# Second cross attention: maxima in row halves, two-bank slots, three score banks, one accumulator bank

## The edit

The products for the maxima take two query tiles at once: rows 0 to 63 hold the high parts of one tile's queries and of the keys, rows 64 to 127 the same for the next tile. The high part of the keys is therefore also kept in the upper rows of a small buffer, `k_up`. A ring slot is now two banks. One reduction takes the maxima of both tiles. Q, T and Y become one item each. The scores use three single banks in place of two pairs, with one exponential for each half of the queries, and the accumulator has one bank, which ScalarE copies out at the end of each head.

```diff
-                for n in range(NCH * NTOK):
-                    steps[4 + n * 45 // (NCH * NTOK)][post if n % 2 else mid] += [("M", order[n // NTOK], n % NTOK)]
+                for n in range(NCH * NTOK // 2):
+                    steps[4 + n * 45 // (NCH * NTOK // 2)][mid] += [("M", order[n // 4], n % 4)]
...
+        k_up = s.sb("k_up", [P, 3, BANK], F32R)
...
-        sc = s.ps("sc", [P, 4, BANK])
-        acc = s.ps("acc", [P, 2, BANK])
-        ring = s.ps("ring", [P, 2, BANK])
+        sc = s.ps("sc", [P, 3, BANK])
+        acc = s.ps("acc", [P, BANK])
+        ring = s.ps("ring", [P, 2, 2, BANK])
... TensorE, item M
-                        last = pe.matmul(ring[:, b, 0:width], q_hh[:, nxt, t * P:(t + 1) * P],
-                                         k_hl[:, lo:lo + width], start=True, stop=True)
+                        pe.matmul(ring[:, b, 0, 0:width], q_hh[0:GROUP, nxt, 2 * t * P:(2 * t + 1) * P],
+                                  k_hl[0:GROUP, lo:lo + width], start=True, stop=True)
+                        last = pe.matmul(ring[:, b, 1, 0:width], q_hh[GROUP:P, nxt, (2 * t + 1) * P:(2 * t + 2) * P],
+                                         k_up[GROUP:P, n % 3, 0:width], start=True, stop=True)
... TensorE, scores
-                        if j >= 2 or part is not head_0:
-                            pe.wait_ge(S["exp_done"], at_.heads(NT, j - 1))
                         for h in range(2):
-                            to = sc[0:size, 2 * ((e + j) % 2) + h, :]
+                            n = 2 * j + h
+                            if n >= 3 or part is not head_0:
+                                pe.wait_ge(S["exp_done"], at_.heads(2 * NT, n - 2))
+                            to = sc[0:size, n % 3, :]
                             pe.matmul(to, k_hl[:, lo:lo + size], q_hh[:, e, cols(h)], start=True, stop=False)
... TensorE, before the first weighing of a head
-                            pe.wait_ge(S["o_done"], at_.heads(1, 1 if at_.head == 0 else 0))
+                            if at_.head:
+                                pe.wait_ge(S["acc_free"], at_.heads(1, 0))
... ScalarE, item K
-                            act.activation(k_hl[:, lo:lo + width], ring[:, b, 0:width], ACT.Copy)\
+                            act.activation(k_up[GROUP:P, order.index(c) % 3, 0:width], ring[GROUP:P, b, 0, 0:width],
+                                           ACT.Copy)
+                            act.activation(k_hl[0:GROUP, lo:lo + width], ring[0:GROUP, b, 0, 0:width], ACT.Copy)\
                                .then_inc(S["hi_done"], 1)
... ScalarE, exponentials and the copy of the accumulator
-                        act.activation(p_full[0:size, j % 3, :].rearrange("p (a b) -> p a b", a=2),
-                                       sc[0:size, x:x + 2, :], ACT.Exp, scale=GROUP ** -0.5).then_inc(S["exp_done"], 1)
+                        for h in range(2):
+                            n = 2 * j + h
+                            act.wait_ge(S["s_ps"], at_.heads(2 * NT, n + 1))
+                            act.activation(p_full[0:size, j % 3, cols(h)], sc[0:size, n % 3, :], ACT.Exp,
+                                           scale=GROUP ** -0.5).then_inc(S["exp_done"], 1)
+                    if part.ends and j == 0:
+                        act.wait_ge(S["pv_done"], at_.heads(NT, 0))
+                        act.wait_ge(S["o_done"], at_.heads(1, 0))
+                        act.activation(o_raw[:], acc[:], ACT.Copy).then_inc(S["acc_free"], 1)
... VectorE, item M
-                            ins = dve.tensor_reduce(part[:, t, c:c + 1], ring[:, b, 0:chunks[c][1]], AX.X, ALU.max)
+                            ins = dve.tensor_reduce(part[:, 2 * t:2 * t + 2, c], ring[:, b, :, 0:chunks[c][1]], AX.X,
+                                                    ALU.max)
```

More of the change, by code:

```diff
@@ L779, in __init__ @@
                 steps[last + 1][post] += [("U", 0, 0)]
-                steps[last + 4][post] += [("Y", 0, 0), ("Y", 1, 0)]
+                steps[last + 4][post] += [("Y", 0, 0)]
             if fills and sums:
                 steps[0][pre] += [("Q", 0, 0)]
-                steps[1][pre] += [("Q", 1, 0)]
                 for n, c in enumerate(order):
                     steps[(2, 4)[n] if c >= OWN else PER * c + 5][pre] += [("K", c, 0)]
-                for n in range(NCH * NTOK):
-                    steps[4 + n * 45 // (NCH * NTOK)][post if n % 2 else mid] += [("M", order[n // NTOK], n % NTOK)]
-                steps[NT - 2][post] += [("T", 0, 0), ("T", 1, 0)]
+                for n in range(NCH * NTOK // 2):
+                    steps[4 + n * 45 // (NCH * NTOK // 2)][mid] += [("M", order[n // 4], n % 4)]
+                steps[NT - 2][post] += [("T", 0, 0)]
             elif fills:
-                steps[0][pre] += [("Q", 0, 0), ("Q", 1, 0)]
+                steps[0][pre] += [("Q", 0, 0)]
                 for n, c in enumerate(order):
                     steps[n + 1][pre] += [("K", c, 0)]
-                    steps[n + 2][mid] += [("M", c, t) for t in range(NTOK)]
-                steps[NCH + 2][mid] += [("T", 0, 0), ("T", 1, 0)]
+                    steps[n + 2][mid] += [("M", c, m) for m in range(NTOK // 2)]
+                steps[NCH + 2][mid] += [("T", 0, 0)]
             for v in values:
@@ L925, in _ @@
                 fetch(w_qk[:, 1, :], "L1_xattn_wqk", i * 2 + 3, S["w_odd"])
-                sp.wait_ge(S["y_sum"], i * 4 + 3)
+                sp.wait_ge(S["y_sum"], i * 2 + 2)
                 fetch(w_o[:, 0, :], "L1_xattn_wo2", i * 2 + 2, S["wo_even"])
-                sp.wait_ge(S["y_sum"], i * 4 + 5)
+                sp.wait_ge(S["y_sum"], i * 2 + 3)
                 fetch(w_o[:, 1, :], "L1_xattn_wo2", i * 2 + 3, S["wo_odd"])
@@ L945, in item @@
                     if kind == "Q":
-                        if c == 0:
-                            pe.wait_ge(S["w_odd" if nxt else "w_even"], at(at_.i, 16, 16 * ((at_.head + 1) // 2 + 1)))
-                        last = pe.matmul(ring[:, b, :], w_qk[:, nxt, 0:P], g.xT[:, cols(c)], start=True, stop=True)
+                        pe.wait_ge(S["w_odd" if nxt else "w_even"], at(at_.i, 16, 16 * ((at_.head + 1) // 2 + 1)))
+                        for h in range(2):
+                            last = pe.matmul(ring[:, b, h, :], w_qk[:, nxt, 0:P], g.xT[:, cols(h)], start=True, stop=True)
                     elif kind == "K":
@@ L952, in item @@
                             pe.wait_ge(S["ctx_loaded"], 16 * (order.index(c) + 1))
-                        last = pe.matmul(ring[:, b, 0:width], w_qk[:, nxt, P:2 * P], ctxT[:, lo:lo + width],
+                        last = pe.matmul(ring[:, b, 0, 0:width], w_qk[:, nxt, P:2 * P], ctxT[:, lo:lo + width],
                                          start=True, stop=True)
@@ L961, in item @@
                             lo, size = tiles[tile]
-                            last = pe.matmul(ring[0:size, b, m * P:(m + 1) * P], ctxT[:, lo:lo + size], w_v[:],
+                            last = pe.matmul(ring[0:size, b, 0, m * P:(m + 1) * P], ctxT[:, lo:lo + size], w_v[:],
                                              start=True, stop=True, skip_group_check=True)
@@ L966, in item @@
                         lo = key_at(nxt, lo)
+                        n = order.index(c)
                         if t == 0:
-                            pe.wait_ge(S["ring_free"], at_.free_through(part.place["K", c, 0]))
-                        last = pe.matmul(ring[:, b, 0:width], q_hh[:, nxt, t * P:(t + 1) * P],
-                                         k_hl[:, lo:lo + width], start=True, stop=True)
-                    elif kind == "T":
[L972 to L976, removed]
+                            pe.wait_ge(S["hi_done"], at_.heads(NCH + 1, NCH + 1 + n + 2))
+                        pe.matmul(ring[:, b, 0, 0:width], q_hh[0:GROUP, nxt, 2 * t * P:(2 * t + 1) * P],
+                                  k_hl[0:GROUP, lo:lo + width], start=True, stop=True)
+                        last = pe.matmul(ring[:, b, 1, 0:width], q_hh[GROUP:P, nxt, (2 * t + 1) * P:(2 * t + 2) * P],
+                                         k_up[GROUP:P, n % 3, 0:width], start=True, stop=True)
+                    elif kind == "T":
+                        pe.wait_ge(S["top_done"], at_.heads(1, 2))
+                        for m in range(NTOK):
+                            last = pe.matmul(ring[:, b, m // 4, m % 4 * P:(m % 4 + 1) * P],
+                                             top[:, m:m + 1].to_broadcast([P, P]), g.ident[:],
                                              start=True, stop=True, skip_group_check=True)
@@ L980, in item @@
                         for h in range(2):
-                            last = pe.matmul(ring[h * GROUP:(h + 1) * GROUP, b, :], ones[:], p_sum[:, prev, cols(h)],
+                            last = pe.matmul(ring[h * GROUP:(h + 1) * GROUP, b, 0, :], ones[:], p_sum[:, prev, cols(h)],
                                              start=True, stop=True, skip_group_check=True)
```

(70 more changed lines are left out.)

7 lines of the change are left out of this document (4 added, 3 removed).

## The computation

```python
def _L1_xattn_ref(x, context, Wq, Wk, Wv, Wo, bo):
    B, N, D_MODEL, H, DH = (2, 256, 128, 16, 64)
    SCALE = DH ** (-0.5)
    q = (x @ Wq).reshape(b, n, H, DH)
    k = (context @ Wk * SCALE).reshape(b, m, H, DH)
    v = (context @ Wv).reshape(b, m, H, DH)
    scores = jnp.einsum('bihd,bjhd->bhij', q, k)
    attn = jax.nn.softmax(scores, axis=-1)
    out = jnp.einsum('bhij,bjhd->bihd', attn, v)
    return out.reshape(b, n, H * DH) @ Wo + bo
```

## The kernel as it stood

| | |
|---|---|
| median of three runs | 5687.55 us (5675.58 to 6871.01) |
| the profiled execution, its own time | 5667.91 us |
| its span in the profile | 5666.0 us |
| TensorE busy over the span | 4788.4 us (85%) |
| VectorE busy | 3876.3 us (68%) |
| ScalarE busy | 2427.2 us (43%) |

### One profiled run, no edit

How to read it: one execution, slowest core, us unless ns; L and a number is a source line. 1 busy time by engine, 2 the same in 40 slices (tenths; PEclk the granted TensorE clock), 3 DMA queues, 4 the chain that set the end, 5 groups by cost and what they waited for, 6 DMA issues and landing times. The chain is left out here.

```text
span 5666.0 us, 68542 instructions
## 1 busy us (share of the span) xinstructions
PE 4788.4 (85%) x21823; PEld 2337.5 (41%) x21823; DVE 3876.3 (68%) x5106; ACT 2427.2 (43%) x3376; POOL 865.6 (15%) x798
## 2 busy tenths in 40 slices
PE   6889677777776767689799999999999999999993
PEld 2333343434343434333344444444444444444441
DVE  3666564646463647456478888888888888888865
ACT  1445454636363636224334444444444444444441
POOL 0000453535352635100100000000000000000000
PEclk6888798989898989867789999999999999999996
DMA  0000000000000000000000000000000000000000
GB/s 18 1 2 0 31 12 10 12 9 12 10 2 19 1 20 1 3 7 1 27 2 2 1 4 2 3 3 3 2 1 3 3 3 3 3 2 1 1 1 8
DMA packets 18027, 34.97 MB, mean 6 GB/s; under 512 B 3418, under 2 KB 12250, under 8 KB 16746
## 3 DMA queue, kind: packets, MB, share of 16 engines
q1 hardware_dynamic: 17642, 30.22, 1.7%
HBM read 29.69 MB, written 0.52 MB: 5 GB/s over the span
## 5 line engine op out<-in xcount | busy, mean ns | idle before, releaser
L1137 DVE TENSOR_REDUCE xat_part<-xat_ring 128x1 f32<-128x512 f32 (+1 forms) x1664 | 1086.5, 668 | 260.1 <-PE xat_ring L969 241.3
L1080 ACT ACTIVATE xat_p_full<-xat_sc 128x1024 f32<-128x1024 f32 (+1 forms) x816 | 835.3, 1024 | 963.4 <-PE xat_sc L1015 959.9
L1167 DVE TENSOR_TENSOR xat_p_sum<-xat_p_sum,xat_p_full 128x1024 f32<-128x1024 f32 x768 | 936.2, 1219 | 43.3 <-ACT xat_p_full L1080 35.6
L996 PE MATMUL xat_acc<-xat_p_full,xat_v 128*64 128x512 f32 (+1 forms) x3264 | 883.4, 620 | 1.5 <-ACT xat_p_full L1080 1.5
L969 PE MATMUL xat_ring<-xat_k_hl,xat_q_hh 128*128 128x512 f32 (+1 forms) x1664 | 717.5, 447 | 53.9 <-DVE xat_k_hl L1134 18.4
L1014 PE MATMUL xat_sc<-xat_q_hh,xat_k_hl 128*128 128x512 f32 (+1 forms) x1632 | 750.5, 460 | 0.0
L1015 PE MATMUL xat_sc<-xat_q_lm,xat_k_h 128*128 128x512 f32 (+1 forms) x1632 | 649.3, 398 | 0.0
L969 PEld LDWEIGHTS xat_ring<-xat_k_hl,xat_q_hh 128*128 128x128 f32 x1664 | 313.6, 190 | 709.2 <-issue 335.0
L1420 PE MATMUL loc_pr<-loc_w_qkv,loc_xs 128*128 128x512 f32 x576 | 359.0, 757 | 102.2 <-DVE loc_cosd L1688 56.4
L1833 POOL PARTITION_ALL_REDUCE quant_top<-quant_part x5 | 1.8, 356 | 2840.6 <-DVE quant_part L1856 2840.6
L1641 POOL TENSOR_TENSOR loc_weights_n<-loc_probs,loc_rinv 128x512 f32<-128x512 f32 (+1 forms) x384 | 303.4, 811 | 453.3 <-DVE loc_rinv L1737 304.3
(11 more groups left out here) (389 smaller groups left out, 6732.7 us busy)
## 6 DMA issues: line engine op xcount, KB each, us to landing
loc_w_qkv<-in_L_ffn_w SPq DMA_DIRECT2D x6, 1536.0 KB, 7.3
loc_w_o<-in_L_ffn_wo SPq DMA_DIRECT2D x6, 512.0 KB, 3.3
xat_ctxT<-in_ctxT SPq DMA_DIRECT2D x12, 256.0 KB, 2.7
xat_w_qk<-in_L_xattn_wqk SPq DMA_DIRECT2D x16, 128.0 KB, 2.4
loc_w<-in_L_ffn_w SPq DMA_DIRECT2D x6, 341.0 KB, 3.0
loc_w<-in_L_ffn_w SPq DMA_DIRECT2D x6, 192.0 KB, 2.4
loc_rope<-in_rope SPq DMA_DIRECT2D x1, 1024.0 KB
xat_w_o<-in_L_xattn_wo SPq DMA_DIRECT2D x16, 64.0 KB, 1.9
```

What stands on the lines that cost most here:

```text
L996: last = pe.matmul(acc[h * GROUP:(h + 1) * GROUP, e, :], v[0:size, t, e * GROUP:(e + 1) * GROUP], p_full[0:size, t % 3, cols(h)], start=(t ...
L1080: act.activation(p_full[0:size, j % 3, :].rearrange("p (a b) -> p a b", a=2), sc[0:size, x:x + 2, :], ACT.Exp, scale=GROUP ** -0.5).then_i ...
L1137: ins = dve.tensor_reduce(part[:, t, c:c + 1], ring[:, b, 0:chunks[c][1]], AX.X, ALU.max)
L1167: dve.tensor_tensor(p_sum[:, e, :], first_in, p_full[:, (j - 1) % 3, :], ALU.add)\
```

## Timing with the edit

The kernel now needs 2.8% less time.

| | before | after |
|---|---|---|
| median of four runs | 5689.44 us | 5528.31 us (5513.86 to 5536.31) |
| ratio, 95% interval | | 0.9722 [0.969, 0.9754] |
| the profiled execution, its own time | 5667.91 us | 5513.86 us |
| its span in the profile | 5666.0 us | 5512.1 us |
| one head, from reciprocal to reciprocal | 163.5 us | 153.7 us |

The change made the kernel 2.8% faster. (One execution of before, 6871.01 us, was a slow one and is left out of the ratio.)

A forecast was written before the change was run, and what follows sets the result against it. TensorE was taken as the bound at 156 us per head; with 136 left, VectorE at 131 and mutual waits, 150 per head was expected, 13.5 less. Over 15 heads, 200 us off 5687.55 gave 5490 us, range 5400 to 5620.

The forecast's parts named there:

- About 20 us per head leave TensorE: Maxima products on TensorE: 52 pairs on overlapping row halves replace 104 products, cutting its 156 us per head to 136.
- VectorE's load: Maxima reductions on VectorE: 52 of 1024 elements at 1219 ns replace 104 of 668 ns, leaving 131 us per head.
- Two engines alternate and each waits for the other: TensorE at about 136 us and VectorE at 131 still wait for each other, so a head takes 150 us.
- the longer key copy: VectorE waits for the longer copy of each key chunk, 13 times half a microsecond, 7 us per head.
- The strongest way to the other side: Row halves do not overlap, TensorE keeps 156 us; score banks and boundary copy add 4 us per head: 5750 us.

## Looking back

### Why the prediction was right, and which of its terms were not

The time, 5528.31 us, lies in the range of 5400 to 5620 us around the 5490 us that were forecast, and the kernel is faster by 2.8% where 3.5% was forecast. That the sum came out so near is luck in good part: two terms were wrong in opposite ways. The row halves were to take about 20 us per head off TensorE, and took 2.8. The waits were to grow, from the 7.5 us per head in which TensorE was not busy before to 14, and shrank to 4.6, by way of the wider slots, to which the prediction gave no term.

**The main cause of the gain is not the row halves, but a wait for a ring bank that went away.** With the pairs undone, every product again on 128 rows, the changed kernel took 5571.84 us: 44 of some 160 us gone. With two reductions in place of one besides, it took 5575.56 us. So 116 us, 6.7 us per head, come from the rest of the change: the items of the next head move through slots of two banks, half as many of them, between the scores and the weighing. Before, a key projection that followed a product for the maxima started 0.808 us after it where 0.33 would do, 10.7 times per head: 5.1 us per head of waiting until VectorE had freed its bank, 3.2 of them behind the reciprocal that occurs once per head. With the rest of the change alone it started without a wait; some 2 us of the 5.1 came back at the products behind the scores. Up to 1 us per head more is TensorE's clock, which fell to its lower level (1.2 GHz) behind that reciprocal in 11 of 14 heads before, and 3 times in 14 heads after. The place alone does not do it: the kernel before with every maxima product in the middle of the step, in single banks, took 5829.93 us. What the wider slots, the merged small items, the score banks and the accumulator copy are worth one by one was not run. The traces show the last two changing little: before, no wait of a score matmul for its bank is among TensorE's waits in 14 heads, so none could be won there, and after, TensorE waited 2.0 us for a score bank and 2.5 us for the accumulator copy.

**"About 20 us per head leave TensorE" was the step that failed.** The row halves do overlap: the two matmuls of a pair start together. That agrees with the Trainium skill, "TensorE: Matmul & The Clock Gate", "Part 3: Packing small matmuls", by which matmuls at different tile positions of the array run concurrently. But the term was mis-sized twice. First, it was taken from busy time, 45 us per head for 104 products, where a product in the stream costs only the distance from its start to the next one's, 0.233 us: 52 products saved are 52 x 0.233 = 12 us, not 20. Second, a pair does not have the shape of its neighbours (64 rows by 128 columns of the array, among matmuls of 128 by 128 and 128 by 64). Each change of shape lengthens the interval before it and the one after it by 0.1 us, and the pairs brought 44 changes more per head (146 in place of 102). In a step without waits the pair won 0.04 us (2.56 us in place of 2.60). Undoing the pairs cost 2.8 us per head. That the change of shape alone does this was seen in the kernel before: its maxima products cut to 64 rows, unpaired, with the same count and the same columns, made it 5909.89 us, 3.8% slower. The Trainium skill says as much in "TensorEngine Tiling (Array Packing)", "Key Properties": a change of tiling mode drains the TensorEngine. The traces here agree that a change costs time and show how much, 0.15 us per change over the head and 0.195 us in a step that waits for nothing.

**VectorE's load was sized well, and did not matter.** 131 us per head were forecast and 131.4 measured, and the reduction took 1183 ns where 1219 had been put. But with the pairs undone, taking the cheaper reduction away besides moved the time only from 5571.84 to 5575.56 us, within the intervals: how long VectorE is busy did not set the pace there.

**"Two engines alternate and each waits for the other", 14 us per head, was too much.** It was the distance from TensorE's 136 us to the 150 forecast. TensorE was busy 149.1 of 153.7 us per head, so 4.6 us were left for all waits. VectorE does wait for the longer key copy, 142.7 us in 14 heads in place of 39.7, close to the 7 us per head that were forecast; but TensorE waited less than before all the same.

**The strongest way to the other side, halves that do not overlap and 5750 us, did not come about.** With the pairs undone the rest of the change alone was still 2.1% faster than before.

### What to carry to other kernels

Price a packed matmul by the distance from start to start in the stream it joins, and count the changes of array shape it brings: among neighbours of another shape, packing two half-height products won 0.04 us of the 0.233 it saves on paper. Where items share a ring of two slots, look at which item stands two places ahead of each: what held TensorE up here was a bank that this item had not yet left, and groups that look better on TensorE (three pairs in a step, or two beside a key chunk) gave everything back to that wait.

### What was not expected of the hardware

- Using half the rows of the same product costs time: 64 rows among matmuls of 128 rows, the same columns and count, 163.5 to 176.3 us per head.
- A change between 128\*128 and 128\*64 is priced like one between 128\*128 and 64\*128: 0.33 us up to the first matmul of the new shape in place of 0.23, and 0.33 behind it. What lengthens the second interval is not settled by these runs.
- A wait also slows what follows it: behind 3.03 us of waiting the granted clock stood at 0.50 for 3.4 us, and a key projection and the four score matmuls behind it took 3.48 us (3084.62 to 3088.10) where the same work elsewhere takes 1.89 us (4006.77 to 4008.66).
- Two half-height matmuls in different row halves start within 0.01 us of each other, each with its own weight load (both loads are recorded at the same start).
